# Latent attention in 64-blocks, the gated linear layer inside it, and two norms in one block

### What is the reference?

```python
# layer 0: layer norm, then an RMS norm ahead of a gated recurrence
x = layernorm(hidden)                       # (x - mean) / sqrt(var + 1e-5)
h = x * rsqrt(mean(x * x) + 1e-6) * norm_w
...
# layer 3: latent attention (16 heads of 8 + a rotary part of 32), causal
x = layernorm(x)
kv = x @ W_kv                               # 128 -> 32
kv = kv * rsqrt(mean(kv * kv) + 1e-6) * g_kv
q, k, v = x @ W_q @ W_qdec, kv @ W_kdec, kv @ W_vdec
qr, kr = rope(x @ W_q @ W_qrope), rope(x @ W_krope)
s = (q @ k.T + qr @ kr.T) / sqrt(40)        # per head, causal mask
attn = softmax(s) @ v @ W_o
# gated linear layer: a product with a folded DFT matrix of 128 x 128
out = residual + attn * silu(x @ M + bias)
```

### Which lines change?

The latent attention scores four heads at once, as a 2 by 2 pattern of array quarters, in blocks of 64 queries or keys; each sub-step takes two of the four blocks of four heads. The causal masks of both score passes are added by TensorE, and the maxima are plain reductions. The exponential covers 640 instead of 768 columns. Values run over 64 keys for two heads in one matmul, in sub-steps 0, 1, 4 and 5, and the products move to sub-steps 2, 3, 5, 6 and 7. The gated linear layer's folded matrix, its products and its Silu move into step 1 of the latent attention; the product with the gate, the addition and the store of the output follow row by row. The layer norm and RMS norm of layers 0 and 3 become one block, and layer 3's weight load is issued inside it. In `quad_attention` the values move to odd sub-steps, several small pieces by one sub-step, and the scratch stores to the next step. Cut to the core:

```diff
+def double_norm(k, call, rms_call, src, mid, dst, weight, rows=P, mean="mean", before=None, gate=None, jobs=(), load=None, ready=None):
...
+    CENTRES = 3 if before else 4
+    middle = lambda t: ps[:, t % CENTRES, :]
+    spread = lambda t: ps[:, CENTRES + t % 2, :]
+    again = lambda t: ps[0:rows, 7, :] if before else ps[0:rows, 6 + t % 2, :]
+    x = lambda t: ps[0:rows, 5 + t % 2, :] if before else mid[:, cols(t)]
...
+        if load is not None:
+            @block.sync
+            def _(sp):
+                sp.dma_start(load[0][:], load[1]).then_inc(s.load_late, 16)
+
...
+        @block.tensor
+        def _(pe):
+            def centre(t):
+                if gate is not None:
+                    pe.wait_ge(s.gate_added, gate * NT + t + 1)
+                at_least(pe, s.ln_free, base + U + t + 1 - CENTRES)
+                nc.tensor.matmul(middle(t), k.cf("centre"), src[:, cols(t)], start=True, stop=True).then_inc(s.ln_centred, 1)
+
+            def variance(t):
+                pe.wait_ge(s.ln_squared, base + t + 1)
+                at_least(pe, s.ln_free, base + U + t - 1)
+                nc.tensor.matmul(spread(t), k.cf("mean"), sq[:, t % 2, :], start=True, stop=True).then_inc(s.ln_var, 1)
+
+            def folds(t):
+                if t == 2 and jobs:
+                    pe.wait_ge(s.load_late, 48)
+                    for (out, a, b), to in zip(jobs, places):
+                        m = nc.tensor.matmul(to, a, b, start=True, stop=True)
+                        m.then_inc(s.fold, 1)
+
+            def product(t):
+                if before:
+                    if t == 0:
+                        pe.wait_ge(s.folded, k.folds)
+                    pe.wait_ge(s.ln_free, base + U + t + 1)
+                    at_least(pe, s.rms_free, rbase + U + t - 1)
+                    nc.tensor.matmul(x(t), before, mid[:, cols(t)], start=True, stop=True).then_inc(s.rms_product, 1)
+
+            def square_mean(t):
+                pe.wait_ge(s.rms_squared, rbase + t + 1)
+                at_least(pe, s.rms_free, rbase + U + t + (0 if before else -1))
+                nc.tensor.matmul(again(t), k.cf(mean, rows=rows, n=rows), sq_r[0:rows, t % 2, :], start=True, stop=True
+                                 ).then_inc(s.rms_mean, 1)
+            norm_steps(pe, (0, centre), (0, folds), (1, variance), (4, product), (5, square_mean))
...
+            norm_steps(act, (0, square), (1, rsqrt), (4, square_again), (5, rsqrt_again))
...
+            norm_steps(dve, (0, gated), (2, exact), (3, folded), (6, exact_again))
...
-KEY_LAG, VALUE_LAG, VALUE_ROW, RING = 4, 6, 2, 4
+KEY_LAG, VALUE_ROW, RING = 4, 2, 4
+        KEY_LAG, VALUE_LAG = 5, 7
...
-                if live(i, 0):
-                    a.wait_parts(sp, i)
-                    if live(i, slots):
-                        at_least(sp, s.at_stacked, 16 * (sd0 + nst * (i - slots + 1)))
-                    at_least(sp, s.at_scratch, 64 * (row0 + i))
-                    for dst, src in a.scratch_stores(i):
+                if live(i, 1):
+                    r = i - 1
+                    a.wait_parts(sp, r)
+                    if r >= slots:
+                        at_least(sp, s.at_stacked, 16 * (sd0 + nst * (r - slots + 1)))
+                    at_least(sp, s.at_scratch, 64 * (row0 + r))
+                    for dst, src in a.scratch_stores(r):
                         sp.dma_start(dst, src).then_inc(s.at_scratch, 16)
...
-                    if live(i, BACK) and x == 0:
-                        turn_back(i)
+                    if x % 2 == 1:
+                        row = KEYED + (x < VALUE_LAG)
+                        if live(i, row):
+                            values(i - row, (i - row) % slots, (x - VALUE_LAG) % HP)
+                            values(i - row, (i - row) % slots, (x + 1 - VALUE_LAG) % HP)
                     if live(i, KEYED) and x == 0:
                         shifts(i, n)
-                    if live(i, BACK) and x == 2:
-                        output(i)
+                    if live(i, BACK) and x == 1:
+                        turn_back(i)
                     if live(i, VALUE_ROW) and x == 2:
                         value_rows(i, (n - VALUE_ROW) % slots)
+                    if live(i, BACK) and x == 3:
+                        output(i)
                     for r in product_at.get(x, ()) if live(i, 0) else ():
                         product(i, n, r)
-                    if live(i, VALUE) and x == 6:
+                    if live(i, VALUE) and x == 7:
                         turn(i)
-                    if x % 2 == 0:
-                        row = KEYED + (x < VALUE_LAG)
-                        if live(i, row):
-                            values(i - row, (n - row) % slots, (x - VALUE_LAG) % HP)
-                            values(i - row, (n - row) % slots, (x + 1 - VALUE_LAG) % HP)
...
-        V = sb("v", [P, slots, 2, 8, 64])
-        m2 = sb("m2", [P, slots, 2, P])
-        mh = sb("mh", [H16, L], a.dtype)
-        pr = sb("pr", [P, RING, 2, 384])
+        V = sb("v", [P, slots, 4, HP, 32])
+        m2 = sb("m2", [P, slots, 4, HP])
+        mh = sb("mh", [HP, 2 * L], a.dtype)
+        pr = sb("pr", [P, HP, 2, 320])
+        SCORED = (((3, 0), (0, 256)), ((1, 0), (2, 128)))
+        VALUES = {0: (0, (0, 1)), 1: (0, (2, 3)), 4: (1, (0, 1)), 5: (1, (2, 3))}
+        KEYED = (((0, 0), (3, 256)), ((1, 0), (2, 192)))
...
-                for q in range(2):
-                    m = nc.tensor.transpose(ps[:, 0, q * P:(q + 1) * P], m2[:, n, q, :], k.cf("identf"))
+                for j in range(4):
+                    out = ps[0:HP, 0, :].rearrange("p (c j t) -> p j c t", c=2, j=4)[:, j]
+                    m = nc.tensor.transpose(out, m2[:, n, j, :], k.cf("identf"))
                 m.then_inc(s.at_shift, 1)
...
+            def masks(bank, name, first, apart):
+                for c in range(2):
+                    for e in range(2):
+                        r = slice(64 * e, 64 * e + 64)
+                        out = ps[64 * c:64 * c + 64, bank + e, first:first + 2 * apart].rearrange("p (b t) -> p b t", b=2)[:, :, 0:64]
+                        rows = k.cb(name, 64 * e, 64)[r, :].unsqueeze(1).to_broadcast([64, 2, 64])
+                        m = nc.tensor.matmul(out, k.cb("ident", 64 * e, 64)[r, :], rows, start=False, stop=True,
+                                             skip_group_check=True)
+                return m
 
             def scores(i, n, x):
                 u = HP * (row0 + i) + x
+                if i == 0 and x == 0:
+                    a.linear_read(pe)
                 if x == 0:
                     pe.wait_ge(s.at_stacked, 16 * (sd0 + nst * (i + 1)))
                 at_least(pe, s.at_max, u)
-                for block_q, cols, keys in ((0, 0, P), (P, P, 2 * P)):
-                    for e in range(2):
-                        q, kk = stacks(n, x, e, stack_rows)
-                        o = ps[:, 2 + e, :]
-                        m = nc.tensor.matmul(o[:, cols:cols + keys], q[:, block_q:block_q + P], kk[:, 0:keys],
-                                             start=True, stop=True)
-                m.then_inc(s.at_score, 1)
+                for j, col in SCORED[x % 2]:
+                    for c in range(2):
+                        for e in range(2):
+                            q, kk = stacks(n, x // 2 * 2 + c, e, stack_rows)
+                            nc.tensor.matmul(ps[64 * c:64 * c + 64, 2 + e, col:col + 64 * (j + 1)],
+                                             q[:, 64 * j:64 * j + 64], kk[:, 0:64 * (j + 1)],
+                                             start=(col == 0), stop=False, skip_group_check=True)
+                first, apart = ((192, 64), (64, 192))[x % 2]
+                masks(2, "causal_q", first, apart).then_inc(s.at_score, 1)
 
             def keyed(i, n, x):
                 u = HP * (row0 + i) + x
                 if x == 0:
                     pe.wait_ge(s.at_mrow, 16 * (md0 + nm * (i + 1)))
                 at_least(pe, s.at_prob, u)
-                for keys, cols, first in ((0, 0, 0), (P, 2 * P, P)):
-                    for e in range(2):
-                        q, kk = stacks(n, x, e, last)
-                        nc.tensor.matmul(ps[:, 6 + e, cols:cols + L - first], kk[:, keys:keys + P], q[:, first:L],
-                                         start=(cols == 0), stop=False, skip_group_check=True)
-
-            def keyed_masks():
-                for e in range(2):
-                    for cols in (0, 2 * P):
-                        m = nc.tensor.matmul(ps[:, 6 + e, cols:cols + P], k.cb("ident"), k.cb("causal_k"), start=False,
-                                             stop=(cols > 0), skip_group_check=True)
-                m.then_inc(s.at_keyed, 1)
-
-            def values(i, n, x):
-                u = HP * (row0 + i) + x
-                pe.wait_ge(s.at_prob, u + 1)
-                if x == 0:
+                for j, col in KEYED[x % 2]:
```

(182 more changed lines are left out.)

225 lines of the change are left out of this document (139 added, 86 removed).

### What did one profiled run look like?

The page is one execution under the profiler, slowest core; times in us unless marked ns, Lnnn a source line. Parts: engine busy times, 40 slices in busy tenths (PEclk is TensorE's granted clock), DMA queues, the critical chain, the costliest instruction groups (busy, mean ns, idle before and its releaser), DMA issues. The chain is left out here.

```text
span 2548.9 us, 64487 instructions
## 1 busy us (share of the span) xinstructions
PE 2066.7 (81%) x26073; PEld 1323.8 (52%) x26073; DVE 1477.1 (58%) x3601; ACT 1135.2 (45%) x1838; POOL 717.8 (28%) x743
## 2 busy tenths in 40 slices
PE   4486899977789997774788886478887579999997
PEld 1132577753257775234555585246653225777774
DVE  5544788725478773544666533567762455666663
ACT  4542566643256664332455532336663421333333
POOL 0302667620266762012221024222200121212210
PEclk8787999998799999886899987679998756999998
DMA  3000000000000000004344212044420012333320
GB/s 127 0 0 0 2 3 3 3 2 0 0 2 3 3 3 2 0 4 135 104 100 107 71 42 86 18 106 95 99 51 0 37 62 84 110 111 115 102 88 34
DMA packets 92661, 122.16 MB, mean 48 GB/s; under 512 B 9344, under 2 KB 78464, under 8 KB 89024
## 3 DMA queue, kind: packets, MB, share of 16 engines
q1 hardware_dynamic: 90328, 113.92, 15.7%
q0 software_dynamic: 2048, 4.20, 0.6%
HBM read 67.75 MB, written 49.15 MB: 46 GB/s over the span
## 5 line engine op out<-in xcount | busy, mean ns | idle before, releaser
L1304 ACT ACTIVATE at_pr<-ps 128x768 f32<-128x768 f32 x256 | 201.1, 811 | 125.8 <-PE ps L1205 98.1
L1606 ACT ACTIVATE at_pr<-ps 128x768 f32<-128x768 f32 x128 | 103.7, 810 | 232.8 <-PE ps L1542 232.8
L697 POOL TENSOR_TENSOR la_tc<-la_ta,la_tb 128x512 f32<-128x512 f32 x128 | 162.7, 1271 | 113.1 <-DVE la_tb L993 109.0
L714 PE MATMUL ps<-w_l0f,la_hs 128*128 128x512 f32 x256 | 153.9, 685 | 46.1 <-DVE la_tb L993 39.6
L1348 DVE TENSOR_REDUCE at_m<-ps 128x2 f32<-128x256 f32 x256 | 108.4, 424 | 130.1 <-PE ps L1205 113.2
L1349 DVE TENSOR_REDUCE at_m<-ps 128x2 f32<-128x512 f32 x256 | 174.4, 681 | 0.0
L1901 POOL TENSOR_TENSOR at_parts<-at_ta,at_tb 128x512 f32<-128x512 f32 x64 | 81.3, 1270 | 293.0 <-DVE at_tb L1891 293.0
L1205 PE MATMUL ps<-cast 64*64 64x256 bf16 x2048 | 149.2, 280 | 0.0
L684 POOL TENSOR_TENSOR la_qn<-la_tc,la_rn 128x512 f32<-128x512 f32 x128 | 134.0, 1047 | 52.9 <-issue 36.9
L991 DVE TENSOR_TENSOR la_ta<-ps,la_tab 128x512 f32<-128x512 f32 x128 | 88.1, 689 | 96.6 <-ACT la_sq L917 96.6
L1222 PE MATMUL ps<-at_ks,at_qs 54*64 54x128 bf16 (+3 forms) x2048 | 92.6, 257 | 61.3 <-ACT at_pr L1304 32.4
(11 more groups left out here) (343 smaller groups left out, 5025.9 us busy)
## 6 DMA issues: line engine op xcount, KB each, us to landing
scratch_latent<-at_parts SPq DMA_DIRECT2D x32, 640.0 KB
at_qs<-scratch_latent SPq DMA_DIRECT2D x32, 320.0 KB
at_ks<-scratch_latent SPq DMA_DIRECT2D x32, 320.0 KB
scratch_alibi<-at_parts SPq DMA_DIRECT2D x32, 192.0 KB
at_ks<-scratch_alibi SPq DMA_DIRECT2D x32, 192.0 KB
scratch_rope<-at_parts SPq DMA_DIRECT2D x32, 192.0 KB
at_ks<-scratch_rope SPq DMA_DIRECT2D x32, 192.0 KB
w_l0f<-in_l0f SPq DMA_DIRECT2D x2, 1689.5 KB, 15.9
```

The costliest lines, as they stand in the source:

```text
L697: nc.gpsimd.tensor_tensor(tc[:, x, :], ta[:, x % 2, :], tb[:, x % 2, :], ALU.add).then_inc(s.la_tc, 1)
L714: nc.tensor.matmul(ps[:, 0, :], hs[:, i % QSLOTS, t * P:(t + 1) * P], w("wq" if p < 2 else "wk"), start=True, stop=True).then_inc(s.la_pro ...
L1304: nc.scalar.activation(pr[:, p % RING, :, :], ps[:, at:at + 2, 0:384], ACT.Exp, scale=scale).then_inc(s.at_prob, 1)
L1606: nc.scalar.activation(pr[:, p % RING, :, :], ps[:, 6:8, 0:384], ACT.Exp, scale=scale).then_inc(s.at_prob, 1)
```

### How long did it take before?

| what | value |
|---|---|
| time, median of 3 runs | 2556.56 us (2553.86 to 2557.31) |
| the profiled execution's own time | 2550.7 us |
| its span | 2548.9 us |
| TensorE busy | 2066.7 us, 81% |
| VectorE busy | 1477.1 us, 58% |
| ScalarE busy | 1135.2 us, 45% |
| GpSimd busy | 717.8 us, 28% |
| TensorE in 2150 to 2200 us (latent attention) | 49.4 of 50 us, granted clock 1.00 |
| TensorE in 1250 to 1400 us (first quad attention) | 125.35 of 150 us, granted clock 0.97 |
| TensorE in 2060 to 2110 us (start of the latent attention) | 32.55 of 50 us, granted clock 0.53 |

### Did it help?

New time over old: 0.9697, so faster.

The changed kernel takes 2476.02 us (median of 4 runs, 2471.09 to 2491.28); the kernel before, measured beside it, 2555.97 us. The ratio is 0.9697, with a 95% interval from 0.9677 to 0.9717: 80 us less by the medians, 72 us by the spans of the two profiled executions (2548.9 and 2477.0 us).

What follows compares the result with a forecast made beforehand. TensorE was taken to set the latent attention's pace, almost without gaps at full clock. Rows 35, norms 27, linear layer 8 and quad attentions 15 us sum to 85 us, so 2472 us, 8 in 10 between 2430 and 2520.

Steps and rivals of the forecast that it cites:

- cheaper rows of the latent attention: Latent attention: score passes, masks and values, less the small transposes, save 2.2 us a row times 16 rows, about 35 us.
- the norms of the last layer: Layer 3's fused norms and the load ahead: VectorE's 39 us plus pipeline fill make 60 us, 20 us saved.
- the quad attentions: Both quad attentions: moving values into steps that wait about 0.4 us for an exponential gives about 15 us over both.
- the linear layer: End after the last attention row shrinks from 22 to about 4 us; first scores some 10 us later; 8 us net.
- fewer columns in four quarters of the array: Latent attention scores: 320 columns a step instead of 384 per two heads, on four quarters; 0.63 us for each score pass.
- The norms of the first layer: Fused norms of the first layer, wholly on the path: 7 us saved.
- The rival: Latent attention: weight loads bind doubled fp32 matmuls, scratch store delays next copy; 3 to 4 us more a row, 2570 us; chance 0.05.

### Why the time was near the forecast, and two steps were wrong

The forecast was 2472 us, from 2430 to 2520; 2476.02 us were measured, 80 us less than before. Time and direction were right, and so was the main mechanism, cheaper rows of the latent attention. But two steps failed: the norms of the last layer, put at 20 us, gave nothing, and the quad attentions gained most of their time at another wait than the forecast named. That the time came out so near was in part luck: the rows, the linear layer and the quad attentions gave 5.6, 3.8 and 3.4 us more than their terms and so covered half of the 23 us that were missing at the norms.

- **The main cause** is that a row of the latent attention costs TensorE, which has almost no gap there, less: 21.97 us instead of 24.87. Put alone into the kernel before, the 64-blocks gave 39 us of the 80 (2520.05 beside 2559.2 us). The reason that the forecast gave, fewer columns in four quarters of the array, holds for the columns of the score pass: with the 384 columns of before instead of 320, in the same matmuls, it went from 0.59 to 0.70 us; before it took 0.76. For the transposed pass, which went from 0.75 to 0.55 us, it is inferred. The size was too small: I counted 2.2 us a row, and it is 2.9, mostly because the two passes with masks came to 1.37 us a sub-step and not to 1.48. Over the stage that is 40.6 us instead of 35. That the quarters must take turns was an idea after the result, and it fell: with the two blocks of each quarter one behind the other in the program the passes stayed at 0.59 and 0.55 us.
- **The norms of the last layer** were to take 60 us where they and the load ahead took 80, and they take 83.8. The step that failed was to count only VectorE's own work, put at 39 us (41.7 in the trace before), and the fill of the pipeline, and no chain of waits. The fused norm has one bank for the second mean, and TensorE and ScalarE serve the product of a tile ahead of the mean of the tile before. So in the last tiles product, mean, two activations and three VectorE steps stand one behind the other, 7.52 us a tile, at a granted clock of 0.52, close to the lower level of 1.2 GHz, in a stretch in which TensorE waited 3.8 us of every 7.5. With the mean put first these tiles took 5.68 us at the same clock, the stage 74.4, and the kernel 2469.58 us. Even so the stage is only 6.5 us shorter than before, where 20 were forecast; what the rest would need was not run.
- **The norms of the first layer** were to give 7 us; the recurrence behind them began 5.6 us earlier. There is no product in that chain, and there are two banks for the second mean.
- **The linear layer** was put at 8 us net, 18 saved at the end and 10 lost at the start. It was 18.6 and 6.8, so 11.8; with the linear layer put back behind the attention the trace gave 11.1.
- **The quad attentions** were put at 15 us, for a shorter wait for the exponential where the values were moved to. The stages became 18.4 us shorter, and with their old order alone the kernel took 2489.28 us, 13.5 us more. But the step that named the wait failed. Of the 18.4 us, 12.0 lie ahead of the first scores of the first quad attention, where TensorE waits once for a load from scratch, 19.7 us before and 8.0 now, and no exponential of the stage has run yet. From their first scores on the two stages gained 2.8 and 1.8 us. So the size was near by luck. The likely cause of the earlier load is that the scratch stores of a later row no longer stand ahead of it in the queue; this move was not run apart.
- **The rival**, that small matmuls would be bound by weight loads and that the next row's copy would wait for the scratch store, did not come. The pass grew when columns were added at the same number of loads, and from 2150 to 2400 us the copy waited 2.8 us for the scratch store in all.

### What carries over to other kernels?

Where one engine has no gaps, count what it spends by differences of starts in one sub-step, term by term; blocks that follow a causal edge more closely paid here even at twice the number of matmuls, as the columns set the pass. Before two norm stages are fused, follow one tile round its ring: here the pace was the whole chain between two uses of a bank, not the busiest engine. Work moved from the end of a kernel into the start of its longest stage is paid there in part, so both ends are to be measured. When a stage gets shorter, look first whether it was the time up to its first result or the time a row takes; a single long wait at the start can be worth more than a short one in every second step.

### What did the hardware show beyond the expected?

Sixteen small fp32 matmul instructions on four quarters ran in 0.59 us whether the program let the quarters take turns or not. The Trainium skill, "TensorEngine Tiling (Array Packing)", section "Key Properties", says that different tiles can load weights and multiply in parallel; the trace agrees, with 0.59 us for 1,280 columns that one after another would, by estimate, take about 2.65. The Trainium skill, "TensorE: Matmul & The Clock Gate", section "The mechanism", says that matmuls start and end in strict order; by that one would look for two blocks on one quarter to hold up the matmuls behind them, and the run with that order does not show it. Its pass stayed at 0.59 us, and its trace records a mask matmul that starts at 2243.74 us, ahead of two score matmuls that stand before it in the program and start at 2243.75 us, so here the measurement decides: the starts were not in strict order between quarters.

The fp32 passes of 64-column tiles were not held up by twice the number of weight loads: from 2250 to 2300 us loads were recorded for 35.3 of 50 us, behind 49.28 us of matmuls, and a pass with the same loads and 384 instead of 320 columns grew from 0.59 to 0.70 us.
